# GpSimd waits for TensorE's builds inside a group's gathers (graph network, first layer)

**Profile.** The page is one execution under the profiler, slowest core; times in us unless marked ns, Lnnn a source line. Parts: engine busy times, 40 slices in busy tenths (PEclk is TensorE's granted clock), DMA queues, the critical chain, the costliest instruction groups (busy, mean ns, idle before and its releaser), DMA issues. The chain is left out here.

```text
span 4689.5 us, 57763 instructions
## 1 busy us (share of the span) xinstructions
PE 3107.2 (66%) x21063; PEld 1734.7 (37%) x21063; DVE 2954.2 (63%) x4699; ACT 2626.4 (56%) x2951; POOL 3000.2 (64%) x3134
## 2 busy tenths in 40 slices
PE   1755555555655555555555677778778787669998
PEld 0222222222222222221112244444444443269997
DVE  6877777777777777765555555555555555554444
ACT  1866666666666666666666666666666665610000
POOL 7577777777777777777777767767676766700000
PEclk8666766666666666665555688888887888679998
DMA  2322323332323233333322455554555555267774
GB/s 64 104 90 92 98 83 96 98 98 83 97 91 98 83 97 98 99 93 94 98 91 81 157 196 179 183 200 168 202 173 197 179 186 197 69 193 240 240 240 171
DMA packets 222923, 632.86 MB, mean 135 GB/s; under 512 B 102523, under 2 KB 157493, under 8 KB 190261
## 3 DMA queue, kind: packets, MB, share of 16 engines
q1 hardware_dynamic: 122639, 577.75, 33.6%
q0 software_dynamic: 100000, 51.40, 7.5%
HBM read 368.92 MB, written 260.00 MB: 134 GB/s over the span
## 5 line engine op out<-in xcount | busy, mean ns | idle before, releaser
L176 POOL DMA_INDIRECT rows<-in_x,src_t x3125 | 2998.5, 960 | 1098.0 <-issue 939.5
L827 ACT ACTIVATE big<-built 128x1000 fp8e4<-128x1000 f32 x2000 | 2270.7, 1187 | 496.7 <-PE built L983 491.8
L983 PE MATMUL built<-key_hot,x_wide 100*128 100x500 bf16 x4000 | 1562.2, 495 | 1236.3 <-ACT big L827 1178.9
L156 DVE TENSOR_TENSOR key_hot<-iota_ps,hk_g 100x4000 bf16<-100x4000 f16 x500 | 1115.3, 2231 | 0.0
L983 PEld LDWEIGHTS built<-key_hot,x_wide 100*128 100x128 bf16 x4000 | 319.2, 109 | 2075.1 <-ACT big L827 1562.4
L516 DVE TENSOR_TENSOR sum_ps<-sum_ps,rows 128x416 f32<-128x416 f32 x250 | 145.8, 583 | 977.5 <-DMA rows<-in_x,src_t 878.2
L941 PE MATMUL wave_bank<-ids,x_wide 128*97 128x480 fp8e4 x2240 | 581.1, 405 | 216.1 <-DVE slots_v L603 216.1
L156 DVE TENSOR_TENSOR x_wide<-iota_ps,hk_g 100x1024 bf16<-100x1024 f16 x500 | 343.5, 687 | 213.8 <-PE built L983 199.0
L941 PEld LDWEIGHTS wave_bank<-ids,x_wide 128*97 128x97 bf16 x2240 | 306.2, 139 | 461.5 <-issue 308.3
L1288 PE MATMUL applied<-counts,x_wide 128*128 128x160 fp8e4 x5780 | 445.7, 234 | 26.7 <-issue 22.9
L812 ACT ACTIVATE msg<-sum_ps 128x416 bf16<-128x416 f32 x250 | 127.6, 510 | 546.7 <-DVE sum_ps L516 546.5
(11 more groups left out here) (169 smaller groups left out, 1371.7 us busy)
## 6 DMA issues: line engine op xcount, KB each, us to landing
stash<-big SPq DMA_DIRECT2D x125, 2000.0 KB
ids<-stash SPq DMA_DIRECT2D x120, 1120.0 KB
counts<-stash SPq DMA_DIRECT2D x125, 880.0 KB, 4.7
rows<-in_x,src_t POOLq DMA_INDIRECT x3125
edge_t<-in_edge_attr SPq DMA_DIRECT2D x61, 800.0 KB, 4.7
counts<-stash SPq DMA_DIRECT2D x5, 1120.0 KB, 7.2
table<-x_wide SPq DMA_DIRECT2D x24, 96.0 KB
big<-in_dst SPq DMA_DIRECT2D x1, 1562.5 KB
```

Source lines behind the costliest of these rows:

```text
L156: return ve.tensor_tensor(out.rearrange("p n (w t) -> p n w t", t=2), row[0:p, 0:w].rearrange("p (w t) -> p w t", t=2).unsqueeze(1).to_bro ...
L176: gp.indirect_dma_start(rows_d[:, j, :], None, nodes, bass.IndirectOffsetOnAxis(ap=src_d[:, j:j + 1].bitcast(U32), axis=0),).then_inc(s, 16)
L827: sc.activation(stage[:, g % 2, :, m0:m0 + 2 * SPAN].rearrange("p c (b d) -> p b c d", b=2), built[n % 2][:, :, 0:KEYS].rearrange("p b (c ...
L983: last = te.matmul(built[n % 2][:, b, 0:KEYS], b_hot[:, r, t, :], key_hot[:, r, t, :], start=True, stop=True)
```

**Timings so far.**

| | before |
|---|---|
| time, median of 3 | 4688.48 us (4685.94 to 4688.76) |
| profiled execution, its own time | 4691.33 us |
| its span | 4689.5 us |
| busy: TensorE matmul, VectorE, ScalarE, GpSimd | 3107.2, 2954.2, 2626.4, 3000.2 us |
| gathers on GpSimd (3125) | 2998.5 us busy, 1098.0 us idle in front of them |
| VectorE's add of the rows: idle, ended by the rows' landing | 878.2 us |
| mean granted TensorE clock | 0.738 |

**Task.**

```python
# first layer
m = relu(node_feat[src] + edge_feat)
neigh = segment_sum(m, dst)
x = _layernorm(x + (1.0 + eps[0]) * node_feat + neigh)
# second layer
out_deg = clip(segment_sum(ones, src), 1.0); in_deg = clip(segment_sum(ones, dst), 1.0)
x = node_f * rsqrt(out_deg)[:, None]
agg = segment_sum(x[src], dst)
x = _layernorm(x + agg * rsqrt(in_deg)[:, None])
```

**Patch.** Inside the 25 gathers of a group from group 5 on, GpSimd waits once (behind the first 13, for build 8 of the same turn), and in turns with visits twice (behind 10, for build 5; behind 18, for build 10).

```diff
+        MID, MID_V = ((13, 8),), ((10, 5), (18, 10))
...
+                                j = 0
                                 if g >= 5:
 
                                     gp.wait_ge(z_agg, g - 1)
                                     gp.sem_inc(s_mark, 1)
-                                gathers(gp, 0, J, x[:, :], rows[:, slot, :, :], src_t[:, slot, :], z_rows[slot])
+                                    for until, stage_n in (MID_V if T_VISIT <= g < T_VISIT + NV // VG else MID):
+                                        gathers(gp, j, until, x[:, :], rows[:, slot, :, :], src_t[:, slot, :], z_rows[slot])
+                                        j = until
+
+                                        gp.wait_ge(z_built[stage_n], g + 1)
+                                        gp.sem_inc(s_mark, 1)
+                                gathers(gp, j, J, x[:, :], rows[:, slot, :, :], src_t[:, slot, :], z_rows[slot])
```

**After the run.** Change in run time: +3.8%.

| | before | after |
|---|---|---|
| median, runs beside each other | 4686.76 us | 4866.27 us |
| ratio, 95% interval | | 1.0383 (1.0371 to 1.0394) |
| profiled execution: own time, span | 4691.33, 4689.5 us | 4869.09, 4867.3 us |
| gathers on GpSimd: busy, idle in front | 2998.5, 1098.0 us | 2999.3, 1275.2 us |
| VectorE's add, idle until the rows have landed | 878.2 us | 1067.6 us |

The account below looks back on a forecast made before the run. GpSimd was taken as the limit through most of the first layer. To 4688 us came 55 us for the turns with degree sums and 95 us for visited turns, giving 4838 us, between 4715 and 4930.

Parts of the forecast that it names:

- nothing can be gained where GpSimd sets the pace: First layer: GpSimd starts a gather each 1.25 us; the change makes none cheaper and only adds waits.
- the stop closes a loop over the turn: First layer: gathers held back land later, so the next turn's add starts later and each turn pays.
- The cost in the turns with degree sums: 59 turns up to 63: the stop for build 8 costs 0.7 to 1.2 us each, some 55 us.
- the restart: Turns with degree sums: GpSimd resumes 0.3 to 0.8 us after build 8 ends, near 1029.4.
- the turns between the degree sums and the visits cost nothing: The 18 turns after those with degree sums: builds come sooner, so no cost was expected.
- The cost in the visited turns: 40 turns with visits: 2.4 us more in each, some 95 us.
- The loop: Visited turns: add to next add becomes 34.5 to 38 us against 34.1, taken as 36.5.
- build 10's end at 23.5 us: Visited turns: build 10 ends 23.5 us after the add starts; seven gathers, 8.8 us, must follow.
- the landing: Visited turns: after the last seven gathers, their rows take 2 to 5 us to land under the visits' loads.
- the sum of 4838 us: Whole kernel: 4688 us plus 55 and 95 us, second layer untouched; range 4715 to 4930 us.
- The way to the other side: Thinner gathers land fast, visited turns fall by 1 us, early stop hidden: 4650 us; faster at all had chance 0.12.

**Why the prediction was right.**

The main cause: outside of the visited turns GpSimd issues one gather each 1.25 us without a break and is what the first layer waits for, and the stops make it stand still. Its idle time in front of the gathers grew by 177.2 us, the span by 177.8. With the same stops, but waiting for builds that are already made, the kernel took 4687.41 us against 4686.77 before, so it is the standing still and not the waits as such.

- That nothing can be gained where GpSimd sets the pace: right. In the turns with degree sums 401 gathers in 500 us became 376, and each took as long as before.
- That the stop closes a loop over the turn (add, build 8, twelve gathers, landing, next add): right. Build 8 starts 14.65 us behind the add before and after. With the stop behind 12 gathers the kernel took 4915.63 us, behind 14 it took 4752.63, behind 13 4866.27.
- The cost in the turns with degree sums, forecast as some 55 us: mis-sized. With the stop of the turns without visits alone the kernel took 4807.44 us, 120.7 us more. The step that failed is the restart, taken as 0.3 to 0.8 us behind the end of build 8, so 0.7 to 1.2 us a turn. In every second turn GpSimd restarts 1.82 us behind the start of build 8's row, some 0.9 us behind its end, and in the others 3.09 us behind the start, some 2.2 us behind the end. The turn grew by 1.4 and by 2.6 us, 2.0 on the mean, and 59 turns of it are 118 us.
- That the turns between the degree sums and the visits cost nothing: right, 241 gathers in 300 us before and after.
- The cost in the visited turns, forecast as some 95 us: mis-sized the other way. With the stops of these turns alone the kernel took 4738.51 us, 51.7 us more. The loop was put at 34.5 to 38 us and taken as 36.5; it is 35.5 on the mean. GpSimd's second restart comes 24.4 us behind the add, close to the forecast (build 10's end at 23.5 us, and the restart); the landing is the term that was off. It was put at 2 to 5 us, and the 36.5 take some 3.5 of it. It measured 2.6 us on the mean, where the kernel before has 5.4.
- The two errors, 66 us too little and 43 us too much, largely cancel. The way of the cost was forecast rightly, but that the sum of 4838 us came out only 28 us under the measured time is partly luck.
- The way to the other side (thinner gathers land faster, visited turns fall, early stop hidden): its first half happened, the landing behind the last gather shrank from 5.4 to 2.6 us on the mean. But GpSimd stands 4.2 us a visited turn at the stops, more than the 2.9 us that it stood for `agg` before, so these turns rose from 34.1 to 35.5 us, and the early stop is not hidden.

Why the landing shrank was not isolated. In five turns from 3000 us on, the add started 9.4 to 11.6 us behind the issue of the visits' loads before and 11.7 to 12.2 us after, so that the rows seem to land when the loads are through. The stop moves the last gather back against these loads: in the turns shown it ended 5.3 us behind their issue before and 9.7 us after. The Trainium skill ("DMA: Bandwidth & Descriptors", on queues, rings and completion order) says that each DMA engine takes turns between its queues, packet by packet; the trace is compatible with it (landing in 5.7 us with the loads in flight, in 1.4 us in the turns with degree sums), but no run here took the loads away, so this is not shown.

**What to carry to other kernels.**

Count the pace of every engine over one turn first: an engine whose instructions follow each other without a gap for the whole turn has no slack, and whatever it stands at a wait put into it is paid in full, each turn, even if its share of busy time is only 64%, as GpSimd's is here. A wait that is already met costs nothing (4687.41 us against 4686.77). For a wait inside such a stream, write down the loop that it closes and compare the place where the stream would be anyway with the place where the awaited event comes: one gather earlier or later decided here between 1.4% and 4.8%. Take the time of a restart from a wait that the trace already shows (0.8 us between the end of `agg` and the next group's gather here, close to the 0.9 us of the short restarts), not from the gap of 0.30 us between instructions.

**What the runs showed of the hardware that was not expected.**

- A standing GpSimd restarts some 0.9 us behind the end of the awaited build: in the turns with degree sums 1.82 us behind the start of a row of two builds that takes 1.85 us (to 0.02 us the same with the stop behind 12 and behind 13 gathers), in the visited turn read 1.40 us behind the start of a row of two that takes 1.01 us. The turns of the next point are the exception.
- In every second turn, and only after GpSimd has stood, something more delays its fourteenth gather: by 1.27 us with the stop right before it, by 0.5 us with the stop one gather earlier, not visibly with the stop one gather later (where GpSimd hardly stands). Since it stays with that gather when the stop moves, it seems to belong to a place in GpSimd's own instructions. SyncE's loads are not it: issued 7.6 us behind the start of build 8's row in place of 3.4 us ahead of it, they left the long restart at 3.10 us. The packets of the two instruction queues (q8, q14 on the page) do not return with it either: between 10 and 17.8 us behind the add, q8 has one in 5 of the 29 turns with the long restart and in 5 of the 29 with the short one, q14 in 2 and in 4. What it is stays open.
- The length of a gather hardly depends on what VectorE does beside it. Between 700 and 2000 us before, gathers took 945 ns on the mean beside an idle VectorE (179 of them) and 946 ns beside one that was busy throughout (704). The Trainium skill ("GPSIMD Engine Reference", Key points) names contention with VectorE's instructions that run in a 2-port perf mode or read two SBUF inputs, on the shared SBUF interfaces; no row here shows it in the gathers, and the 42 beside VectorE's `rel<-dst_t,base_all`, which reads two tiles in SBUF, took 945 ns.
